# Reordering and delaying the later weight transfers of an eight-core attention, recurrence and expert kernel

## What was changed

Only SyncE's list changes. The second part of `mv` goes ahead of `wo`. `signs` and `bo0` go behind the fourth scores, `l1_w` and `bo1` behind the sixth. The shared expert's weights and the routing weights go behind the first state of the recurrence instead of the seventh scores, and the twelve expert pieces behind states 2, 4, ..., 24 instead of scores 8 to 15. Nothing is added or taken away.

```diff
                 sp.wait_ge(s_s, 3)
+                sp.dma_start(mv[:, MVCUTS[1]], a["mv"][:, MVCUTS[1]]).then_inc(s_mv[1], 16)
                 sp.dma_start(wo[:], a["wo"]).then_inc(s_wo, 16)
-                sp.dma_start(mv[:, MVCUTS[1]], a["mv"][:, MVCUTS[1]]).then_inc(s_mv[1], 16)
                 sp.wait_ge(s_s, 4)
-                sp.dma_start(l1_w[:], a["l1_w"]).then_inc(s_l1w, 16)
                 sp.dma_start(signs[:], a["signs"]).then_inc(s_signs, 16)
                 sp.dma_start(bo0[:], a["bo0"].partition_broadcast(P)).then_inc(s_bo0, 16)
-                sp.wait_ge(s_s, 5)
+                sp.wait_ge(s_s, 6)
+                sp.dma_start(l1_w[:], a["l1_w"]).then_inc(s_l1w, 16)
                 sp.dma_start(bo1[:], a["bo1"].partition_broadcast(P)).then_inc(s_bo1, 16)
-                sp.wait_ge(s_s, 7)
+
+                sp.wait_ge(s_st, 1)
                 sp.dma_start(shared_gu[:], a["shared_gu"]).then_inc(s_ws, 16)
                 sp.dma_start(shared_down[:], a["shared_down"]).then_inc(s_wsd, 16)
                 sp.dma_start(route_w[:], a["route_w"]).then_inc(s_wr, 16)
                 for q in range(EQ):
                     for n, w in enumerate(("gate_w", "up_w", "down_w")):
-                        sp.wait_ge(s_s, 8 + (3 * q + n) * (NR - 8) // (3 * EQ))
+                        sp.wait_ge(s_st, 2 + 2 * (3 * q + n))
                         sp.dma_start(expert[:, n, ECUT * q:ECUT * q + ECUT], a[w][:, ECUT * q:ECUT * q + ECUT]).then_inc(s_we[n][q // 2], 16)
```

## The computation

```python
# layer 0: multi-head attention (16 heads of 64) over the context and 128 memory rows
k_ext = concat([keys @ wk_w + wk_b, mk]); v_ext = concat([values @ wv_w + wv_b, mv])
attn = softmax(q @ k.T / 8);  x = x + tanh(g_xattn[0]) * ((attn @ v) @ wo_w + wo_b)
# layer 0: three dense layers whose weights are +1 or -1 (k0, k1, k2: signs), relu between them
x = x + tanh(g_ffn[0]) * L0_ffn(layernorm(x))
# layer 1: a recurrence over the 64 positions
r = decay * r + kt * vt;  inp = (qt * r) @ Wi.T + bi;  gate = sigmoid(inp @ Wg.T + bg)
state = tanh((gate * state + (1 - gate) * inp) @ A.T + inp @ Bm.T)
x = x + tanh(g_xattn[1]) * (state @ Wo.T + bo)
# layer 1: 32 experts, 8 chosen for each token by group, and one shared expert
h = silu(flat @ wg.T) * (flat @ wu.T);  out = sum(w * (h @ wd.T)) + shared
x = x + tanh(g_ffn[1]) * out
```

## Baseline

| what | before |
|---|---|
| median of 3 executions | 132.59 (129.74 to 139.2) |
| the profiled execution, its own time | 130.27 |
| span of its slowest core (all 8: 126.5 to 128.7) | 128.7 |
| busy: TensorE, VectorE, ScalarE, GpSimd | 119.0, 76.8, 60.2, 43.5 |
| granted TensorE clock, share of full | 1.00 |
| `wo` (512 KB): issued, then to landing | 12.55, 6.0 |
| second part of `mv` (256 KB): issued | 12.92 |
| `l1_w` (384 KB): issued, then to landing | 15.29, 5.6 |
| `signs` (448 KB): issued, then to landing, first used | 15.66, 6.3, 30.2 |
| `bo0`, `bo1`: issued | 16.83, 21.36 |
| twelve expert pieces (256 KB each): issued, then to landing | 30.47 to 53.30, 3.2 to 4.9 |

### One profiled run, no edit

One profiled execution on the slowest core, in us unless ns is written; L12 is line 12 of the kernel. 1 busy time (PEld: TensorE's weight loads), 2 busy tenths in 40 slices (PEclk: granted clock), 3 DMA queues, 4 the chain that ended last, 5 costly groups with the idle time before them and its releaser, 6 DMA issues.

```text
span 128.7 us, 4271 instructions; the slowest of 8 cores (126.5 to 128.7 us)
## 1 busy us (share of the span) xinstructions
PE 119.0 (92%) x1555; PEld 104.2 (81%) x1555; DVE 76.8 (60%) x316; ACT 60.2 (47%) x225; POOL 43.5 (34%) x77
## 2 busy tenths in 40 slices
PE   4989969599999999999999999999999999999981
PEld 4868657489888987789989988898989998978660
DVE  3636737277749199794343256477746566798832
ACT  4056637468593454766323333233355462354530
POOL 2304514457994425574001003010614310350700
PEclk9999999999999999999999999999999999999999
DMA  2999897002470533510000000000010000000000
GB/s 78 186 222 298 279 276 184 22 8 71 137 236 10 132 115 67 202 67 0 5 3 3 5 0 0 0 0 5 0 33 8 0 5 3 0 25 0 0 18 10
DMA packets 5044, 8.72 MB, mean 68 GB/s; under 512 B 736, under 2 KB 1824, under 8 KB 5024
## 3 DMA queue, kind: packets, MB, share of 16 engines
q1 hardware_dynamic: 5024, 8.45, 24.0%
HBM read 8.19 MB, written 0.13 MB: 65 GB/s over the span
## 4 chain that ended last, share of the span: by engine, by line
PE 82%; DVE 8%; issue 4%; ACT 3%; POOL 1%; DVEq 0%; POOLq 0%; ACTq 0%
PE bank L1006 10%; PE bank L818 7%; PE score L1032 7%; PE bank L1100 6%; PE bank L967 6%; PE score L1035 5%; PE score L890 5%; PE bank L902 5%; PE bank L919 4%; PE bank L934 3%; PE bank L868 3%; PE score L1074 3%; PE bank L833 3%; PE bank L924 2%; PE bank L842 2%
## 5 line engine op out<-in xcount | busy, mean ns | idle before, releaser
L386 POOL TENSOR_TENSOR prob<-prob,inv_sum 128x256 f32<-128x256 f32 x32 | 19.1, 615 | 22.0 <-DVE inv_sum L594 21.9
L507 ACT ACTIVATE state<-bank 128x4 f32<-128x4 f32 x64 | 11.1, 173 | 30.8 <-PE bank L1006 30.2
L716 DVE SCALAR_TENSOR_TENSOR gated<-bank,state 128x4 f32<-128x4 f32 x63 | 10.2, 161 | 21.7 <-ACT state L507 20.8
L1006 PEld LDWEIGHTS bank<-gated,half_a 128*128 128x128 f32 x126 | 18.8, 189 | 4.1 <-DVE gated L716 2.0
L1006 PE MATMUL bank<-gated,half_a 128*128 128x4 f32 x126 | 21.5, 241 | 0.2
L437 POOL TENSOR_TENSOR hid<-gu,chosen 128x256 f32<-128x256 f32 x16 | 9.7, 616 | 23.6 <-DVE gu L785 12.9
L469 ACT ACTIVATE prob<-score,row_min 128x256 f32<-128x256 f32 x32 | 15.0, 473 | 4.8 <-DVE row_min L591 3.3
L818 PE MATMUL bank<-ident 128*128 128x128 f32 x71 | 13.8, 316 | 1.8 <-POOL ident L443 1.8
L381 POOL TENSOR_TENSOR rstd<-mean_var,minus_half 128x1 f32<-128x1 f32 x9 | 5.0, 557 | 28.7 <-DVE mean_var L562 28.7
L599 DVE COPY pt<-bank 128x512 f32<-128x512 f32 x16 | 11.0, 687 | 2.9 <-PE bank L902 2.6
L1100 PE MATMUL bank<-expert,h_t 128*64 128x128 f32 (+1 forms) x96 | 12.0, 286 | 0.6 <-DVE x_q L688 0.6
(11 more groups left out here) (161 smaller groups left out, 234.1 us busy)
## 6 DMA issues: line engine op xcount, KB each, us to landing
expert<-in_gate_w SPq DMA_DIRECT2D x4, 256.0 KB, 4.0
expert<-in_up_w SPq DMA_DIRECT2D x4, 256.0 KB, 4.1
expert<-in_down_w SPq DMA_DIRECT2D x4, 256.0 KB, 3.6
q_mk<-in_q_mk SPq DMA_DIRECT2D x2, 256.0 KB, 5.9
mv<-in_mv SPq DMA_DIRECT2D x2, 256.0 KB, 7.4
q_mk<-in_q_mk SPq DMA_DIRECT2D x1, 512.0 KB, 9.5
v_w<-in_v SPq DMA_DIRECT2D x1, 512.0 KB, 11.0
wo<-in_wo SPq DMA_DIRECT2D x1, 512.0 KB, 6.0
```

Of the source, the lines that this page charges most:

```text
L386: nc.gpsimd.tensor_tensor(pb, pb, inv_sum[:, i % 2, e:e + 1].to_broadcast([P, KW]), ALU.mult).wait_op(s_inv, i + 1, GE).then_inc(s_pn, 1)
L507: nc.scalar.activation(of_step(state[:, h, :], t), of_step(B_Z[h][:, 0:TH], t), ACT.Tanh).wait_op(s_z, t + 1, GE).then_inc(s_st, 1)
L1006: nc.tensor.matmul(of_step(B_Z[t // SH][:, 0:TH], t), half_a[:, 0, :], gated[:, (t - 1) % 2, :], start=False, stop=True, skip_group_check= ...
```

## A guess before measuring

TensorE was taken to bound the kernel where the change acts. New waits 0 us, stalls 0 to 0.3 us, attention's end 0.2 us: about 0.3 us off the profiled 130.27 us, so 130.0 us, between 128.6 and 132.7 us.

## Measured

Run time went down by 1.1%.

| what | before | after |
|---|---|---|
| median of 20 executions each | 131.43 (129.74 to 140.42) | 129.72 (127.97 to 131.76) |
| the profiled execution, its own time | 130.27 | 129.25 |
| spans of its eight cores | 126.5 to 128.7 | 126.1 to 127.7 |

The ratio of after to before is 0.989, with a 95% interval of [0.9854, 0.9925]. That is 1.1% faster, some 1.4 us. It is clear of the noise and under 2%. The median of before in the table ahead was of 3 executions, this one is of 20. The medians are of all executions and the ratio of the fast ones alone, so the two differ a little (131.43 to 129.72 us is 0.987).

A forecast was written before the change was run, and what follows sets the result against it.

The forecast's parts named there:

- no new wait for data: Attention and recurrence steps: moved recurrence and expert weights land before first use, so no new wait on the path, 0 us.
- TensorE's stalls for no visible reason: TensorE stalls while transfers run, chiefly 1.08 us at 16.59 us; queue there stays as full, so gain 0 to 0.3 us.
- The strongest way to the other side: Recurrence steps: a 1.08 us-like stall in each of three fetches costs 3 us, 133 us; slower by over 2%: 0.07.
- The term for the end of the attention: End of the attention: TensorE idles 0.59 us in all; taking the transfers away may give 0.2 us of it.

## Looking back

### Why the prediction was right, and where it was off

- That the kernel would stay within 2% and be a little faster than before, near 130.0 us between 128.6 and 132.7 us: it took 129.72 us, a ratio of 0.989 [0.985, 0.993]. That the number came within 0.3 us is in part luck. The sum started from the 130.27 us of the profiled execution, 1.2 us under the median of before (131.43 us), and took off 0.3 us, where the ratio makes 1.4 us: the two errors nearly cancel.
- That no new wait for data would come up, because the recurrence weights and the expert weights would land well ahead of use: so it was. The recurrence weights were issued at 22.6 us, landed 3.3 us later and were first used at 35.0 us (35.8 before). The last expert piece was issued at 73.5 us, no piece took over 5.2 us, and the first expert product came at 83.9 us (85.0 before). From the first recurrence step to the last 55.8 us passed in both kernels.
- The term of the sum that was mis-sized is what TensorE's stalls for no visible reason would give back, put at 0 to 0.3 us. Summed over the five places where they fall (16, 23, 28, 34 and 56 us) they cost 1.80 us per core before and 0.51 us after, 1.29 us less (0.67 us in a second profiled execution of the changed kernel). The mean start of TensorE's last matmul over the eight cores moved by 1.00 us, from 124.59 to 123.59 us; the changed kernel took 0.17 us longer over the first 6 us, ahead of the first transfer that the change moves.
- Why it was mis-sized: it went by one stall of one core, 1.08 us at 16.59 us, and by the queue there, which stays nearly as full. That one was rightly said to stay (three cores lost time there after, up to 1.5 us). The larger one, 1.36 us behind the matmul at 23.64 us on the same core, had no place in the sum: the trace names GpSimd as its releaser. Six of the eight cores broke off after the same matmul, three of them with no engine named. And the 384 KB of recurrence weights that left the queue of 15 to 23 us, for which the prediction counted nothing, are what that stall hung on.
- The strongest way to the other side was that transfers beside the recurrence steps would stall their serial chain, for 133 us. With twice the expert bytes sent there, at a DMA share of 0.91, the steps of the profiled execution still took 55.8 us. TensorE's next block of instructions lands 3.6 to 14.4 us ahead of its use from 55 to 86 us in the changed kernel, and only 1.3 to 3.0 us ahead in the attention from 16 to 43 us.
- The term for the end of the attention, 0.2 us of 0.59 us of idle time, was nothing: TensorE was busy 13.42 of 14 us with the transfers gone and 13.41 with them.

The main cause: TensorE's own instructions arrive in blocks of 256, as DMA packets beside those of the data (the trace has 13 packets of 16,384 bytes in the instruction queue, and TensorE's stops lie 256 records or a multiple of it apart). In the attention a block lands barely before it is needed, and a burst of weights delays it. Most of the gain is the stall at 23 us, 0.82 us per core on average before (six of eight cores, up to 1.84 us) and 0.06 us after. It went when the 384 KB of recurrence weights left the burst of 15 to 23 us: with these and the second bias alone moved the ratio was 0.992 [0.987, 0.997] and the stall was on no core, though five cores then lost time at 28 us (0.54 us per core). It came back, on five of eight cores with up to 2.9 us, when 384 KB that no one reads were sent in their place in the changed kernel, ratio 1.005 [0.999, 1.011]. The expert weights' move took away 0.3 us at 34 us and 0.2 us at 56 us; alone it gave 0.996 [0.989, 1.003], not clear of noise, with both of these stalls gone from the profile. The order of memory values and output weights gave nothing that can be measured (1.003 [0.995, 1.012]).

A long stop can cost more than itself. With only the order of memory values and output weights changed, and with the 384 KB added to the changed kernel, TensorE of the slowest core stopped at 23 us for 1.90 and 2.73 us; behind that its granted clock was at half for 3.4 us, and the next blocks took 1.4 to 1.6 us more than on cores at the full clock. The profiled execution of the kernel before kept its full clock. The slowest core had a mean granted clock under 0.99 in 6 of 11 timed executions of the kernel before and in none of 6 with the recurrence weights alone moved. How much of the gain this makes isn't shown.

What stays open: when TensorE asks for a block isn't in the trace, so it isn't shown whether the packet waits behind data in one DMA engine or in the memory. On all eight cores of the kernel before, data packets were under way when the one for the 23 us place began. Nor is it shown why the same program loses 1.5 us at 16 us on one core and nothing on its neighbour. The slowest of eight cores makes the time, so one late block on one core is enough. And the stalls are read from one profiled execution of each kernel (two of the changed one), the ratios from many.

### What to carry to other kernels

A transfer that nobody waits for still costs if it runs where an engine goes through its instructions fast: send late what is needed late, and keep bursts out of the stretches with many small matmuls. Look for a group of equal instructions torn apart at the same instruction on several cores and 256 records apart; count the records before you believe the releaser that is named. Compare such stalls over all cores, since the slowest one changes from run to run, and see whether the granted clock fell behind a long one.

### What the runs showed of the hardware

- The packet of 256 instructions itself takes 1.03 us (median of 832; 0.88 to 2.25 us). TensorE went on with the new block 1.0 to 1.6 us after the packet's end where it had stopped for it.
- One late block stopped TensorE for up to 3.00 us, with the DMA share from 22 to 26 us, around the stop, at 0.11 and at 0.86 in the four microseconds ahead: a stall can show where the transfers are already over.
- Behind a stop of 1.90 us the granted clock went to half of full (the 1.2 GHz level) at 25.9 us and came back at 29.3 us; behind one of 2.73 us it was at half from 27.2 to 30.6 us; behind one of 3.00 us it stayed full.
- The Trainium skill ("Runtime: NRT & Kernel Launch", section "Instruction fetch mechanics") calls the cost of crossing a 16 KiB boundary mostly hidden. In the steps and the expert part of the changed kernel the trace agrees: 3.6 us and more from landing to use, no loss. Between 16 and 56 us of the kernel before it doesn't, with 1.80 us lost per core at four boundaries, and the measurement decides.
